# Attention output transposed by VectorE in 32x32 blocks, with one side bank in place of two and three banks for the transposed scores

### What is the reference?

```python
x = x + xattn(layernorm(x), ctx)      # below
x = x + ffn(layernorm(x))             # top 2 of 16 experts, and a shared one

def xattn(x, c):                      # x, c: 64 x 64 x 256
    q, k, v = split_heads(Wq x + bq), split_heads(Wk c + bk), split_heads(Wv c + bv)
    q, k = rotary(q), rotary(k)
    scores = einsum('bhtc,bhsc->bhts', q, k) / sqrt(8)
    out = einsum('bhts,bhsc->bhtc', softmax(scores), v)
    return Wo merge_heads(out) + bo
```

### Which lines change?

- VectorE transposes `bank_o` in blocks of 32x32 into `O` (slot 3), takes the reciprocals from `O` (slot 4), and multiplies into `On`; in even steps GpSimd does that product. Once for a pair VectorE transposes `On` into `OT` (slot 7). The six TensorE transposes of a pair and ScalarE's copies to `O` and `OT` are gone.
- The rows of the output weights are reordered to fit (`w_o`, eight small loads in step 0).
- Up to step 62 all that went through `bank_a` goes through `bank_b`, and `bank_a` is the third bank of the transposed scores. The logits of a group and the positions of the tokens go to the free half of `bank_o`.
- The output product moves from slot 1 to slot 2, the update of `X` to slot 3, its statistics to slot 7, their sums to the next step. The routing instructions are spread over other slots.

```diff
-    PLACED = [(8 * g + 17, 6) for g in range(6)] + [(62, 6), (66, 4), (69, 2)]
+    PLACED = [(8 * g + 18, 2) for g in range(6)] + [(62, 6), (66, 4), (69, 2)]
...
+        w_o = sb("w_o", [P, P])
         O = sb("O", [P, T])
         rden = sb("rden", [P, 16])
-        On = [sb(f"On{i}", [P, 2, P]) for i in range(2)]
+        On = sb("On", [P, T])
...
-            return (bank_st + bank_s)[(H * (r - WIDE) + k) % 5] if r >= WIDE else bank_st[k % 2]
+            if r >= WIDE:
+                return (bank_st + bank_s)[(H * (r - WIDE) + k) % 5]
+            return (*bank_st, bank_a)[(H * (r - WIDE) + k) % 3]
+
+        def bank_of_maxima(r):
+
+            return bank_b if r < WIDE else bank_a
...
+        def by_head(t):
+
+            return t[:].rearrange("p (q r) -> p q r", r=32)[:, :, 0:2 * D + 2].rearrange("p q (g e) -> p q g e", g=2)
+
+        def by_batch(t):
+
+            return t[:].rearrange("p (q b g e) -> p q b g e", b=2, g=2, e=D)
...
+                if at.r == 0:
+                    sp.wait_ge(s_zero, 11)
+                    for q in range(4):
+                        for b in range(2):
+                            row = 32 * q + 16 * b
+                            sp.dma_start(w_o[row:row + 16, C * b:C * b + C],
+                                         w6[16 * q:16 * q + 16, 5, :]).then_inc(s_wo, 16)
...
+                if at.r % 2 == 0 and at.has(-1):
+                    wait(pool, s_rc, at.value(1, 0))
+                    nc.gpsimd.tensor_tensor(
+                        by_batch(On)[:, :, at.mod(2, -1)], by_head(O)[:, :, :, 0:D],
+                        rden[:].rearrange("p (q g o) -> p q g o", g=2, o=1).to_broadcast([P, T // 32, 2, D]),
+                        ALU.mult).then_inc(s_On, 1)
...
-                        nc.scalar.activation(Mt[:, m, :], bank_a[:].bitcast(BF16)[0:4 * H, 0:P], ACT.Copy).then_inc(s_tme, 1)
-                    if k == 2 and at.has(-1):
-
-                        wait(act, s_PV, at.value(2, 0))
-                        wait(act, s_T1, at.value(1, -1))
-                        nc.scalar.activation(O[:], bank_o[:, 0:T], ACT.Copy).then_inc(s_Oe, 1)
...
-                            bank_a[:].rearrange("p (g e) -> p g e", e=D)[:, 0:32, :], ACT.Copy).then_inc(s_Ve, 1)
-                    if k == 7 and at.r % 2 == 0 and at.has(-2):
-
-                        wait(act, s_BT, at.pairs(-2, add=1))
-                        wait(act, s_WO, at.pairs(-2))
-                        nc.scalar.activation(OT[:], bank_b[:, 0:T], ACT.Copy).then_inc(s_BTe, 1)
...
-            SPREAD = {(0, 6): (0,), (0, 7): (1,), (1, 0): (2,), (1, 1): (3,), (1, 6): (4,), (1, 7): (5,),
-                      (2, 1): (6,), (2, 6): (7,), (2, 7): (8,), (3, 0): (9,), (3, 1): (10,), (3, 7): (11,),
-                      (4, 1): (12,), (4, 6): (13,), (4, 7): (14,), (5, 0): (15,), (5, 7): (16, 17), (6, 0): (18, 19)}
+            SPREAD = {(0, 7): (0,), (1, 4): (1,), (1, 5): (2,), (1, 7): (3,), (2, 4): (4,), (2, 5): (5,),
+                      (2, 7): (6,), (3, 4): (7,), (3, 5): (8,), (3, 7): (9,), (4, 4): (10,), (4, 5): (11,),
+                      (5, 3): (12,), (5, 4): (13,), (5, 5): (14,), (6, 0): (15,), (6, 3): (16,), (6, 4): (17, 18),
+                      (6, 6): (19,)}
...
+                    stats_at = 7 if at.r < DRAIN - 1 else 3
+                    if at.r % 2 == 1 and at.has(-3) and k == stats_at:
 
                         wait(dve, s_x2, at.pairs(-3, add=1))
-                    if at.r % 2 == 1 and at.has(-3) and k == 4:
-                        wait(dve, s_st2, at.pairs(-3, add=1))
+                    late_sums = at.r % 2 == 1 and at.has(-3) and k == 4 and at.r >= DRAIN - 1
+                    sums = late_sums or at.r % 2 == 0 and at.has(-4) and k == 0 and at.r < DRAIN - 1
+                    if sums:
+                        wait(dve, s_st2, at.pairs(-3 if late_sums else -4, add=1))
...
-                    if k == 2 and at.r % 2 == 1 and at.has(-3):
+                    if k == (3 if at.r < WIDE else 2) and at.r % 2 == 1 and at.has(-3):
...
-                    if k == 5 and at.has(-1):
-                        o = bank_a[:, 0:T].rearrange("p (a j e) -> p a j e", a=2, e=32)[:, :, :, 0:2 * D + 2]
-                        o = o.rearrange("p a j (g e) -> p a j g e", g=2)
-
-                        wait(dve, s_T1, at.value(1, 0))
+                    if k == 3 and at.has(-1):
+
+                        wait(dve, s_PV, at.value(2, 0))
                         wait(dve, s_On, at.value(1, -1))
-                        nc.vector.reciprocal(rden[:].rearrange("p (a j g) -> p a j g", a=2, g=2),
-                                             o[:, :, :, :, D]).then_inc(s_rc, 1)
+                        if (at.r, 2) in PLACED[:6]:
+                            dve.wait_ge(s_pos, PLACED.index((at.r, 2)) + 1)
+                        nc.vector.transpose(O[:], bank_o[:, 0:T]).then_inc(s_Oe, 1)
+                    if k == 4 and at.has(-1):
+                        wait(dve, s_Oe, at.value(1, 0))
+                        nc.vector.reciprocal(rden[:].rearrange("p (q g) -> p q g", g=2),
+                                             by_head(O)[:, :, :, D]).then_inc(s_rc, 1)
+                    if k == 5 and at.r % 2 == 1 and at.has(-1):
                         wait(dve, s_rc, at.value(1, 0))
-                        half = at.mod(2, -1)
-                        if half == 0:
-
-                            wait(dve, s_BT, at.pairs(-1, add=-1))
+                        wait(dve, s_OT, at.pairs(-1))
                         nc.vector.tensor_tensor(
-                            On[at.odd_pair(-1)][:, :, C * half:C * half + C]
-                            .rearrange("p a (j g e) -> p a j g e", g=2, e=D), o[:, :, :, :, 0:D],
-                            rden[:].rearrange("p (a j g o) -> p a j g o", a=2, g=2, o=1)
-                            .to_broadcast([P, 2, H // 2, 2, D]),
+                            by_batch(On)[:, :, 0], by_head(O)[:, :, :, 0:D],
+                            rden[:].rearrange("p (q g o) -> p q g o", g=2, o=1).to_broadcast([P, T // 32, 2, D]),
                             ALU.mult).then_inc(s_On, 1)
+                    if k == 7 and at.r % 2 == 0 and at.has(-2):
+
+                        wait(dve, s_On, at.value(1, 0))
+                        wait(dve, s_WO, at.pairs(-2))
+                        nc.vector.transpose(OT[:], On[:]).then_inc(s_OT, 1)
...
+            def output(at):
+
+                if at.r == 3:
+                    pe.wait_ge(s_wo, 16 * 8)
+                held(at, bank_b, (s_OT, at.pairs(-3, add=1), NP), (s_tme, at.value(1, 2), NB))
+                nc.tensor.matmul(bank_b[:, 0:T], w_o[:], OT[:], start=True, stop=True).then_inc(s_WO, 1)
...
+                                held(at, bank_b, (s_x2, at.pairs(-3, add=1), NP), (s_tme, at.value(1, 2), NB))
...
-                        wait(pe, s_exp, at.value(8, k - 4 if (at.r, k) >= (WIDE, 5) else k - 1 if (at.r, k) < (WIDE, 2) else 0))
+                        if at.r < WIDE:
+                            wait(pe, s_exp, at.value(8, k - 2))
...
-                    if not even and k == 1 and at.has(-3):
-
-                        held(at, bank_b, (s_BTe, at.pairs(-3, add=1), NP))
-                        nc.tensor.matmul(bank_b[:, 0:T], w[:, 5, :], OT[:], start=True, stop=True).then_inc(s_WO, 1)
+                    if at.r >= WIDE and not even and k == 1 and at.has(-3):
+                        output(at)
...
-                    if k == 4 and at.has(-1):
-
-                        wait(pe, s_Oe, at.value(1, 0))
-                        held(at, bank_a, (s_tme, at.value(1, 2), NB))
-                        if (at.r - 1, 6) in PLACED and not at.has(1):
-                            wait(pe, s_rt, placed(PLACED.index((at.r - 1, 6)), 1) - 1)
-                        for t in range(2):
-                            last = nc.tensor.transpose(bank_a[:, P * t:P * t + P], O[:, P * t:P * t + P], ident[:])
-                        last.then_inc(s_T1, 1)
+                    if (at.r, k) in PLACED[:6]:
+
+                        g = PLACED.index((at.r, k))
+                        wait(pe, s_rt, ranked(g, 12 + SIZES[g]))
+                        nc.tensor.matmul(bank_o[:, T:T + W], low[:, 0, :], MM[:, 0:W], start=True, stop=False)
+                        nc.tensor.matmul(bank_o[:, T:T + W], low[:, 1, :], CU[:, g, 0:W], start=False,
+                                         stop=True).then_inc(s_pos, 1)
+                    if at.r < WIDE and not even and k == 2 and at.has(-3):
+                        output(at)
                     if k == 6 and at.has(0):
                         values(at, 0)
-                    if even and k == 6 and at.has(-2):
-
-                        wait(pe, s_On, at.value(1, 0))
-                        held(at, bank_b, (s_rope, at.value(1, 7), NB))
-                        if at.i is None:
-                            wait(pe, s_lge, logits_read(at.pairs(-6, add=1)))
-                        for t in range(2):
```

(89 more changed lines are left out.)

2 lines of the change are left out of this document (removed).

### What does the profiler show before the change?

How to read it: one execution, slowest core, us unless ns; L and a number is a source line. 1 busy time by engine, 2 the same in 40 slices (tenths; PEclk the granted TensorE clock), 3 DMA queues, 4 the chain that set the end, 5 groups by cost and what they waited for, 6 DMA issues and landing times. The chain is left out here.

```text
span 712.4 us, 19341 instructions
## 1 busy us (share of the span) xinstructions
PE 671.9 (94%) x5967; PEld 470.9 (66%) x5967; DVE 581.1 (82%) x1521; ACT 519.8 (73%) x1211; POOL 470.1 (66%) x818
## 2 busy tenths in 40 slices
PE   2689999999999999999999999999999999999995
PEld 1455666666666666666666666666588888888884
DVE  5789999999899999989989998998657444466665
ACT  4278998999898888988898988888741455555540
POOL 3676778676788877877887887883453056656652
PEclk9999999999999999999999999999999999999997
DMA  5666634445556455444455454544139455688764
GB/s 167 183 182 195 183 114 146 141 125 167 145 171 186 150 176 166 141 145 151 148 159 160 132 153 146 152 150 145 48 123 278 131 149 164 223 256 295 255 222 147
DMA packets 97145, 118.80 MB, mean 167 GB/s; under 512 B 12820, under 2 KB 81303, under 8 KB 97048
## 3 DMA queue, kind: packets, MB, share of 16 engines
q1 hardware_dynamic: 89684, 100.16, 47.2%
q0 software_dynamic: 6864, 16.93, 6.6%
q10 hardware_dynamic: 500, 0.49, 0.3%
HBM read 76.87 MB, written 42.11 MB: 167 GB/s over the span
## 5 line engine op out<-in xcount | busy, mean ns | idle before, releaser
L1185 DVE TENSOR_REDUCE M<-bank_s 128x2 f32<-128x512 f32 x512 | 337.5, 680 | 25.9 <-PE bank_s L1431 20.6
L851 ACT ACTIVATE Pr<-bank_st 128x512 f32<-128x512 f32 x503 | 291.3, 594 | 29.8 <-PE bank_st L1492 25.4
L1431 PE MATMUL bank_s<-QK 72*128 72x256 bf16 x1024 | 189.6, 275 | 9.3 <-DMA QK<-parts 6.4
L1492 PE MATMUL bank_st<-QK 98*128 98x256 bf16 x1006 | 193.9, 274 | 4.1 <-DMA QK<-Mt 3.0
L1416 PE MATMUL bank_o<-Pr,wide 128*32 128x256 f32 x2048 | 137.8, 384 | 0.5 <-ACT Pr L851 0.5
L1492 PEld LDWEIGHTS bank_st<-QK 98*128 98x128 bf16 x1006 | 81.9, 97 | 75.3 <-ACT Pr L851 28.1
L787 POOL DMA_INDIRECT results<-Pr,ids_out x79 | 78.3, 991 | 78.9 <-issue 41.8
L1431 PEld LDWEIGHTS bank_s<-QK 72*128 72x128 bf16 x1024 | 95.4, 98 | 36.5 <-DVE M L1185 13.8
L755 POOL TENSOR_TENSOR work<-turned,tab 128x256 f32<-128x256 f32 x62 | 45.7, 737 | 76.8 <-ACT turned L817 76.4
L1626 PE MATMUL bank_st<-QK,xn 128*128 x316 | 82.0, 382 | 0.4 <-issue 0.4
L1416 PEld LDWEIGHTS bank_o<-Pr,wide 128*32 128x32 f32 x2048 | 55.7, 109 | 34.9 <-issue 13.5
(11 more groups left out here) (183 smaller groups left out, 1049.4 us busy)
## 6 DMA issues: line engine op xcount, KB each, us to landing
QK<-parts SPq DMA_DIRECT2D x127, 288.0 KB
parts<-parts_sb SPq DMA_DIRECT2D x64, 192.0 KB, 2.4
wide<-slots SPq DMA_DIRECT2D x79, 130.0 KB, 2.5
ctx_kv<-ctx_dram SPq DMA_DIRECT2D x64, 128.0 KB, 2.6
xT_all<-results SPq DMA_DIRECT2D x14, 512.0 KB, 5.0
QK<-w_gu SPq DMA_DIRECT2D x8, 512.0 KB, 4.7
parts<-parts_sb SPq DMA_DIRECT2D x31, 128.0 KB, 3.0
X<-x_dram SPq DMA_DIRECT2D x7, 512.0 KB, 5.3
```

The source lines that it names most:

```text
L851: nc.scalar.activation(Pr[k][:], bank_of_scores(at.r, k)[:], ACT.Exp, scale=SCALE).then_inc(s_exp, 1)
L1185: nc.vector.tensor_reduce(M[:, c, 2 * ORDER[k]:2 * ORDER[k] + 2], bank_s[S_BANK[c][k]][:].rearrange("p (a s) -> p a s", a=2), AX.X, ALU.ma ...
L1431: last = nc.tensor.matmul(bank_s[S_BANK[at.mod(2)][k]][:, T * t:T * t + T], Q[c][0:KR, ORDER[k], P * t:P * t + P], K[c][0:KR, ORDER[k], :] ...
L1492: last = nc.tensor.matmul(bank_of_scores(at.r, k)[:, T * s:T * s + T], K[c][0:MROW + 2, ORDER[k], P * s:P * s + P], Q[c][0:MROW + 2, ORDER ...
```

### How long did it take before?

| | PE | PEld | DVE | ACT | POOL |
|---|---|---|---|---|---|
| busy us | 671.9 | 470.9 | 581.1 | 519.8 | 470.1 |
| share of the span | 94% | 66% | 82% | 73% | 66% |

### What was expected?

TensorE (198.07 of 200 us busy) and VectorE (187.42) were both taken as close to setting the pace. At best a pair falls to 14.95 us, the kernel by 5 us, mostly eaten by waits: 713 us, range 703 to 724.

### What happened to the run time?

Slower: a run takes 3.4% more time than it did.

The changed kernel took 740.3 us (738.9 to 741.06), the kernel before 715.67 us in the same comparison. The ratio is 1.0344, with a 95% interval of 1.0317 to 1.037: 25 us slower, outside the predicted range.

What follows compares the result with a forecast made beforehand.

Steps and rivals of the forecast that it cites:

- TensorE relieved of six transposes in a pair of batches, 1.2 us: Attention loop: six float32 transposes leave TensorE per pair, 1.2 us; some 35 us of the kernel if TensorE alone set the pace.
- VectorE gains 0.80 us in a pair: Attention loop: VectorE loses two reciprocal-product couples, 0.98 us, and gains transposes, reciprocals and a product, 1.78 us: 0.80 us more work per pair.
- The idle time of 0.95 us in a pair would shrink to 0.15 us, and short waits would eat the gain: VectorE in the loop: added work leaves 0.15 us idle per pair; short waits eat most of the at best 5 us gain.
- The third bank: Attention loop: the change gives ScalarE's exponentials a third bank; the prediction names it without a separate size.
- The way to the other side, 724 us: VectorE's new instructions overlap less and it waits for GpSimd before the merged transpose: 0.3 us more per pair; slower, chance 0.38.

### Why was the prediction wrong?

The prediction was 713 us (703 to 724), no change to speak of; the kernel took 740.3 us where the one before took 715.67 us.

**The main cause.** The single side bank moved the output product of each odd step on TensorE from slot 1 to slot 2, behind 16 value products, and with it the update of `X` on VectorE from slot 2 to slot 3. From the start of one score product for VectorE's row maxima to the start of the next (slots 3 and 4), TensorE then took 2.09 us instead of 1.57 us. VectorE lives on three banks of scores, which it reduces in about 0.6 us each. In the longer gap it ran dry and waited 9.4 us in 200 us for the output product, and TensorE waited for reductions in its turn, 11.9 us in 200 us. With the two side banks and the old order put back and every new VectorE instruction kept, the kernel took 719.95 us; with only the output product and the update moved in that kernel, no bank shared, it took 740.63 us. With the output product in slot 2 but ahead of the value products, it took 735.22 us, at a gap of 2.33 us. So this move is shown as the cause of some 20 of the 25 us. How they follow from the gap is read from the timelines, and the length of the gap alone does not give them. The other 4 to 5 us arise ahead of the loop.

**TensorE relieved of six transposes in a pair of batches, 1.2 us.** The transposes are gone, but 1.2 us was too high for them. It adds up durations that overlap with those of the neighbours. In the timeline of before, from the start of two transposes to the start of what followed, they took 0.22 us (those of `O`, twice in a pair) and 0.27 us (those of `On`, once), 0.71 us in a pair. TensorE's busy time in a pair fell from 14.92 us (197.72 by 13.25 pairs, 150 to 350 us) to 14.64 us (184.85 by 12.63), and to 14.49 us with the two side banks put back (192.90 by 13.31). The prediction rightly did not book it as a gain. In the changed kernel TensorE stood still for reductions to free a bank: 11.9 us in 200 us ahead of products, and 21.6 us ahead of weight loads, which partly overlap with products.

```profile
PEld bank_s L1459 <- DVE M L1207: 21.6, 35, 1.1
...
PE bank_s L1459 <- DVE M L1207: 11.9, 22, 0.9
```

**VectorE gains 0.80 us in a pair.** The prices of the single instructions were near: the new transposes out of the bank lasted 0.437 us each, the merged one 0.431 us, the reciprocals 0.234 us, the product 0.281 us, where the prediction counted 0.39, 0.39, about 0.2 and 0.21 us from start to start. The Trainium skill, "VectorE: DVE Perf Modes", section "The three transpose paths", says that VectorE transposes blocks of 32x32 only and gives 311 ns for 128x128 in bf16; here three transposes of 128x128 in float32, those of the logits out of a bank, took 0.316 us each. The sum was too high all the same. VectorE's busy time in a pair went from 14.09 us (186.65 by 13.25 pairs) to 14.26 us (179.97 by 12.63 pairs), +0.17 us, though the new instructions added 0.97 us of durations in a pair (25.6 us by 12.63 pairs against 14.0 us by 13.25). The routing instructions, moved to other slots, gave back 0.63 us (17.3 and 26.5 us by the same pairs), and the reductions 0.34 us (129.9 and 140.8 us by the same pairs). With the two side banks put back it was 14.15 us, in a pair of 15.02 us: VectorE's load, which the prediction took for the danger, did not make the loop slower than before.

**The idle time of 0.95 us in a pair would shrink to 0.15 us, and short waits would eat the gain.** This is the step that failed. The idle time went up to 1.58 us (15.84 less 14.26). The prediction named the right bank and the right update, but a different wait: TensorE for the update of `X` ahead of the next projection. What the trace shows is VectorE in front of that update, waiting for the output product. The prediction gave its wait no size and read idle time as room that work can fill. It never asked what stands on TensorE between two score products. The longer gap could be worked out from the timeline of before: 1.57 us, and about 0.5 us for the output product put into it.

**The third bank.** The prediction booked nothing for it, and rightly: with the bank left unused the changed kernel took 741.13 us.

**The way to the other side, 724 us.** It had the sign right and the mechanism wrong. Between 150 and 350 us VectorE's merged transpose didn't wait for GpSimd's product (idle 0.0 us before it), and VectorE's work in a pair grew by less than counted, not by more.

**What is left.** The kernel with two side banks is still 0.5% slower than before (719.95 to 715.56 us), at a pair of 15.02 us against 15.09. So that loss doesn't lie in the steady loop. The timelines put it into the first steps: the first update of `X` starts 7.0 us later than before (70.00 and 63.02 us), the last one 5.3 us later (528.87 and 523.55 us). SyncE's queue in the kernel with two side banks:

```profile
38.19 5.79 SPq L546 DMA_DIRECT2D w_o<-w  x8
44.02 0.90 SPq L498 DMA_DIRECT2D ctx_kv<-ctx_dram  x2
45.02 1.61 SPq L464 DMA_DIRECT2D QK<-parts  x2
```

The eight small loads of the reordered weights hold the queue for 5.79 us, and the load of `QK` parts behind them starts at 45.02 us, where the kernel before issued its own at 38.27 us. TensorE waits 4.7 us for it, against 1.5 us before the change. From 50 to 60 us the granted clock was 0.66 against 1.00 before the change, between its two levels of 1.2 and 2.4 GHz, right after a stretch of 5 us in which TensorE was busy for only 0.75 us. Of this kernel's five runs one took 715.61 us, at a mean granted clock of 0.996; the others took 719.9 to 721.07 us, at 0.987 to 0.994. That these loads are the cause was read from the traces and not tried.

The changed kernel is late by 4.9 us at its first update of `X`, which stands one slot later there. It issues the same loads over 4.66 us, from 38.50 us on, but these can't be the whole of it by holding the queue: the first exponential starts at 42.1 us instead of 37.8, ahead of the first load that stands behind them in the queue (43.20 us). What else delays its first steps was not tried.

### What carries over to other kernels?

Where two engines feed each other in order through a few banks, ask of each stretch of the producer how long it makes nothing for the consumer, and compare that with what the banks hold. Moving one product of 0.5 us across a block of other work, and the update that reads it, cost 20.7 us here, though it added no instruction to any engine. An engine's idle share is not room for more work until it is known which instruction the idle time stands in front of. Before a buffer is merged away, list what order the merged one forces.

### What did the runs show of the hardware?

A VectorE instruction with two operands in SBUF can be held by GpSimd. In the kernel before, the same 128x16 instruction took 0.62, 0.16 and 0.64 us within 2 us; VectorE's timeline, then GpSimd's:

```profile
225.44 0.62 DVE L1078 TENSOR_TENSOR CU<-CU,route_sb 128x16 f32<-128x16 f32 x1
...
226.58 0.16 DVE L1078 TENSOR_TENSOR CU<-CU,route_sb 128x16 f32<-128x16 f32 x1
...
227.26 0.64 DVE L1078 TENSOR_TENSOR CU<-CU,route_sb 128x16 f32<-128x16 f32 x1
```

```profile
225.30 0.72 POOL L760 TENSOR_TENSOR work<-work 128x256 f32<-128x256 f32 x1
225.99 0.72 POOL L763 TENSOR_TENSOR parts_sb<-work 128x256 bf16<-128x256 f32 x1
...
227.20 0.67 POOL L770 TENSOR_TENSOR work<-work,parts_sb 128x256 f32<-128x256 f32 x1
```

The two long ones end within 0.04 us of the end of the GpSimd instruction that was running when they began (225.30 and 0.72 make 226.02; 227.20 and 0.67 make 227.87). The short one began 0.13 us before the end of such an instruction (226.58; 225.99 and 0.72 make 226.71) and was over 0.03 us behind it, so it fits too. The Trainium skill, "SBUF — State Buffer", section "Who interferes with whom", says that a VectorE instruction with two SBUF inputs contends with a GpSimd instruction that reads SBUF; the trace agrees. In the stretch of 150 to 350 us the mean of this instruction fell from 474 ns to 219 ns when it was moved to other slots, and all routing instructions together went from 26.5 us (75 of them) to 17.3 us (70). That is the largest single part of why VectorE's busy time hardly grew.

Eight loads of 16 rows of 256 bytes (4.0 KB each) took SyncE's queue 4.66 us in the changed kernel and 5.79 us with two side banks, 0.58 and 0.72 us for one, where a load of `ctx_kv` of 128.0 KB next to them took 0.45 us.
